# Attention and mixture-of-experts block on eight cores: inputs projected by halves of the contraction, stacks of the last two quads issued last, and the last quad's row maxima added by a product

## Chip, cores, metric

The kernel runs on all 8 cores of one Trainium2 chip. The time is device microseconds of the slowest core; a trace is one execution recorded by the hardware profiler, shown for its slowest core (core 5 before). Engines: PE is TensorE (PEld its weight loads), DVE VectorE, ACT ScalarE, POOL GpSimd; SP issues DMAs and does no arithmetic. The cores don't talk to each other.

## What is computed

A post-LN transformer block on x of shape (4, 1024, 256), 16 heads of 16:

```
qkv = x @ w_qkv.T + b_qkv ; scores = q*scale @ k.T + block mask (own block, or block 0 of 24)
x = layernorm(x + softmax(scores) @ v @ w_out.T + b_out)
shared = sum of 2 MLPs (256 -> 512 -> 256, silu)
routed = top-8 of 64 experts (256 -> 64 -> 256, silu), gates renormalised
x = layernorm(x + routed + shared)
```

## The kernel before

Core 2b+h has batch row b and half of its queries: 512 query tokens (4 tiles of 128), all 1024 tokens as keys. Every float32 operand is split in an f16 high part and an f16 low part; a product is three f16 products (high*high, low*high, high*low), accumulated in PSUM. ACT makes the high parts (`input_high`, L456), DVE the low parts (`input_low`, L608).

**Inputs.** SP issues in this order: `wa` columns of the keys (256 KB), first half of the tokens `xk` (512 KB), the bias rows (2 x 10.5 KB, after a memset), second half of `xk` (512 KB), the three other blocks of `wa` (256 KB each), then router weights, b2 and hidden biases (L354 to L363). A load holds both 128-row halves k of the contraction of 256, so a projection starts when a whole block is there. The bias rows are split by POOL (L404 to L408), after POOL's two memsets.

**Projections.** Six of them (`PROJECTIONS`): keys of pair 0 for both halves of the tokens, queries of pair 0, the same for pair 1. PE's products are L891, with the bias product L897 at the end of each. ACT evicts the high part (keys `kh` L462; queries L466, in two copies under a head mask), DVE the low part (L614, L619; in the trace the queries' parts lie in `xk`). Values follow, by halves of a token tile (`half_values`, the products at L881), eviction L470.

**Stacks.** The 16 heads are four quads of four. For a quad the score product has 96 rows of contraction: key high, low, high against query high, high, low. DMAs inside SBUF lay these out: `ks` for keys (L339), `qz` for queries (L348), in four groups (`STACK_GROUPS`): 0 is quad 0 pair 0, 1 is quad 0 pair 1, 2 is quad 1 (both pairs), 3 is quads 2 and 3. A group is three key DMAs and three query DMAs. SP issues the keys of group 0 and the queries of all groups; POOL issues the keys of groups 1 to 3, ahead of its load of the second group of FFN weights (`graw`, L400, 1 MB) and its work on the first (L433 to L439).

**Maxima and scores.** Rows 96 and 97 of the stack are a constant (`SROW`, keys) against minus the row maximum of the query, high and low part, so that the score product comes out with its maximum subtracted. For each quad PE makes 12 score tiles for maxima (L964, L968), DVE reduces them (L652), PE transposes the maxima (L976, L978), DVE makes high and low part (L660, L663, L665: `mrh`, which lies in `braw`, and `mrl`), and SP copies them into `qz` with two DMAs (L373). The first score product of a quad (`scores`, L1011) waits for them (`s_row`). Six steps of scores per quad, each with an exponential on ACT (L493) and, by twos, the values (L1022). PE's order is written out: all 24 maxima of quads 0 and 1, then one step of scores and nearly two maxima in turn, so scores of quad q run beside maxima of quad q+2. DVE's order is that of the ring entries (maxima, rows, `normalize`, features).

After quad 3: output projection, LN 1, and the FFN (40 chunks, products at L881) from about 98 us to the end.

## Time and profile before

| | us |
|---|---|
| median of 3 runs (212.29, 213.65, 213.69) | 213.65 |
| the profiled execution, its own time | 211.48 |
| span of its slowest core, 5 (others 205.4 to 208.8) | 209.7 |
| PE busy | 177.5 (85%) |
| DVE, ACT, POOL busy | 121.1, 107.2, 79.2 |
| share of the chain that ended last: PE, DMA, DVE | 68%, 19%, 6% |

The chain is followed back from the last instruction to what released each step. A DMA in it is time in which the core's last finisher waited for a transfer. PE's busy time is modelled and no measure of its pace; the spacing of the starts is.

### The profile page before, as it was taken

The page shows a single profiled execution, that of the slowest core. Times are in us where ns is not written, and L with a number is a line of the kernel's source. Part 1 is how long each engine was busy: PE and PEld are TensorE (multiplying, and loading weights), DVE is VectorE, ACT ScalarE, POOL GpSimd, SP SyncE. Part 2 cuts the span into 40 slices and gives each one's busy share as a digit, 9 for nine tenths or more (in the row PEclk, how much of TensorE's full clock was granted, in tenths as well). Part 3 has the DMA queues.
Part 4 walks back from the last instruction along what each step waited for, and adds up shares of the span by engine and source line. Part 5 has one row for each costly group of instructions (what it writes and reads, how often), then busy time and mean ns, then how long its engine had stood idle before and what let it go on. Part 6 is the DMA issues. An engine that isn't in the chain of part 4 may idle for free.

```text
span 209.7 us, 4151 instructions; the slowest of 8 cores (205.4 to 209.7 us)
## 1 busy us (share of the span) xinstructions
PE 177.5 (85%) x1684; PEld 118.3 (56%) x1684; DVE 121.1 (58%) x252; ACT 107.2 (51%) x165; POOL 79.2 (38%) x103
## 2 busy tenths in 40 slices
PE   0379955197998948998999999999999999999990
PEld 0025643073555534677767666666666666666680
DVE  5234876089879430166675327769778644444474
ACT  3245511006564825656995446766667544444452
POOL 8982699399999999940000000000000000000000
PEclk9999999679999996999999999999999999999999
DMA  5863499990605050504000399994763600000002
GB/s 146 174 229 135 105 183 213 213 254 4 206 0 205 0 206 2 202 17 186 3 0 0 47 227 210 210 232 131 248 131 71 129 0 3 0 0 3 0 0 100
DMA packets 9002, 23.21 MB, mean 111 GB/s; under 512 B 1348, under 2 KB 3140, under 8 KB 7704
## 3 DMA queue, kind: packets, MB, share of 16 engines
q1 hardware_dynamic: 7352, 13.19, 28.1%
q0 software_dynamic: 1632, 9.77, 15.4%
q8 instruction: 13, 0.21, 0.4%
q14 instruction: 5, 0.04, 0.1%
HBM read 19.11 MB, written 0.66 MB: 94 GB/s over the span
## 4 chain that ended last, share of the span: by engine, by line
PE 68%; DMA 19%; DVE 6%; SPq 2%; ACT 2%; issue 2%; DVEq 0%; ACTq 0%
PE ps L881 52%; DMA qz<-mrl 9%; DMA qz<-xk 6%; PE ps L891 5%; DMA xk<-x_keys 4%; PE ps L1011 3%; PE ps L1022 2%; SPq L348 1%; DVE mx L652 1%; PE ps L897 1%; PE ps L1161 1%; PE ps L964 1%; SPq L373 1%; DVE xk L619 1%; DVE ps L660 1%
## 5 line engine op out<-in xcount | busy, mean ns | idle before, releaser
L881 PE MATMUL ps<-gh,probs 128*128 128x256 f16 x320 | 54.4, 273 | 0.0
L881 PE MATMUL ps<-xh,gh 128*128 128x512 f16 (+1 forms) x172 | 47.8, 364 | 0.7 <-ACT xh L505 0.7
L537 ACT ACTIVATE wa<-ps,bcol 128x512 f32<-128x512 f32 x40 | 27.3, 686 | 34.1 <-PE ps L881 34.1
L881 PE MATMUL ps<-gl,probs 128*128 128x256 f16 x160 | 43.6, 273 | 0.0
L881 PEld LDWEIGHTS ps<-gh,probs 128*128 128x128 f16 x320 | 31.3, 98 | 11.3
L493 ACT ACTIVATE probs<-ps 128x1024 f32<-128x1024 f32 (+1 forms) x24 | 21.9, 952 | 15.5 <-PE ps L1011 15.5
L439 POOL TENSOR_TENSOR gl<-graw,gh 128x512 f16<-128x512 f32 x24 | 26.9, 1145 | 0.0
L652 DVE TENSOR_REDUCE mx<-ps 128x2 f32<-128x512 f32 x32 | 20.3, 679 | 10.3 <-PE ps L964 10.2
L881 PE MATMUL ps<-xh,gl 128*128 128x512 f16 (+1 forms) x86 | 24.3, 364 | 0.0
L881 PEld LDWEIGHTS ps<-xh,gh 128*128 128x128 f16 x172 | 16.6, 98 | 11.2 <-ACT xh L505 1.2
L767 DVE TENSOR_TENSOR probs<-xk,probs 128x512 f16<-128x512 f32 x32 | 21.9, 684 | 0.1
L548 ACT ACTIVATE probs<-xk 128x512 f16<-128x512 f32 x32 | 19.9, 623 | 3.2 <-DVE xk L762 3.2
L964 PE MATMUL ps<-ks,qz 128*128 128x256 f16 x64 | 11.9, 292 | 9.7 <-DMA qz<-xk 7.7
L762 DVE TENSOR_TENSOR xk<-wa,qz 128x512 f32<-128x512 f32 x16 | 11.1, 691 | 14.4 <-ACT wa L537 14.4
L1011 PE MATMUL ps<-qz,ks 128*128 128x64 f16 (+2 forms) x176 | 13.9, 226 | 5.0 <-DMA qz<-mrl 5.0
L881 PEld LDWEIGHTS ps<-gl,probs 128*128 128x128 f16 x160 | 15.7, 98 | 1.8
L433 POOL TENSOR_SCALAR graw<-graw 128x512 f32<-128x512 f32 x24 | 14.1, 618 | 3.5 <-DMA graw<-w_ffn 3.4
L436 POOL TENSOR_SCALAR gh<-graw 128x512 f16<-128x512 f32 x24 | 14.1, 607 | 0.0
L891 PE MATMUL ps<-xh,wah 128*128 128x512 f16 (+2 forms) x20 | 5.5, 371 | 10.0 <-ACT xh L456 10.0
L881 PEld LDWEIGHTS ps<-xh,gl 128*128 128x128 f16 x86 | 8.4, 98 | 8.9
L470 ACT ACTIVATE vs<-ps 128x512 f32<-128x512 f32 x4 | 2.4, 598 | 21.0 <-PE ps L881 21.0
L1011 PEld LDWEIGHTS ps<-qz,ks 128*128 128x128 f16 x176 | 8.6, 99 | 7.5 <-DMA qz<-mrl 5.9
(148 smaller groups left out, 258.3 us busy)
## 6 DMA issues: line engine op xcount, KB each, us to landing
graw<-w_ffn POOLq DMA_DIRECT2D x8, 1024.0 KB, 6.4
qz<-gate_rows SPq DMA_DIRECT2D x8, 512.0 KB, 7.4
ks<-gate_rows SPq DMA_DIRECT2D x4, 512.0 KB, 17.1
graw<-w_ffn SPq DMA_DIRECT2D x2, 1024.0 KB, 6.8
wa<-w_attn SPq DMA_DIRECT2D x4, 256.0 KB, 7.9
xk<-x_keys SPq DMA_DIRECT2D x2, 512.0 KB, 6.3
qz<-xk SPq DMA_DIRECT2D x3, 256.0 KB, 12.7
ks<-kh POOLq DMA_DIRECT2D x2, 256.0 KB, 7.2
```

Of the source, the lines that this page charges most:

```text
L433: pool.tensor_scalar(src[:, cols], src[:, cols], SW, 1.0, ALU.mult, ALU.mult).then_inc(s_split, 1)
L436: pool.tensor_scalar(high[:, cols], src[:, cols], 1.0, 1.0, ALU.mult, ALU.mult).then_inc(s_split, 1)
L439: pool.tensor_tensor(low[:, cols], src[:, cols], high[:, cols], ALU.subtract).then_inc(s_split, 1)
L493: act.activation(probs[unit % 2][:, 2 * c:2 * c + 2, 0:w], ps[:, score_bank(n, 0):score_bank(n, 0) + 2, 0:w], ACT.Exp, scale=HD**-0.5 / SQ ...
L537: act.activation(hs[c % 4], ps[:, c % U_BANKS, :], ACT.Silu, bias=bcol[:, c:c + 1], scale=1.0 / (SX * SW)).then_inc(s_silu, 1)
L548: act.activation(hh[c % 4], hc[c % 4], ACT.Copy).then_inc(s_hh, 1)
L652: dve.reduce_max(dst, src, axis=AX.X).then_inc(s_free, 1)
L767: dve.tensor_tensor(hl[c % 4], hc[c % 4], hh[c % 4], ALU.subtract).then_inc(s_hl, 1)
L881: last = pe.matmul(dst, s, m, start=start and n == 0, stop=stop and n == len(terms) - 1, skip_group_check=skip)
L891: pe.matmul(ps[:, n, dst], (wah, wal)[a][:, k, col0:col0 + 128], (xh, xl)[b][:, k, tokens], start=start and a == b == k == 0, stop=False, ...
L964: last = pe.matmul(ps[:, bank, 256 * (t % 2):256 * (t % 2) + 256], qz[:, q, c, e, TB * t:TB * t + TB], keys, start=True, stop=True)
L1011: last = pe.matmul(ps[:, score_bank(n, e), dst:dst + w], ks[:, q, c, TB * i:TB * i + TB], qz[:, q, c, e, src:src + w], start=True, stop=True)
```

## The change

1. Inputs: five loads on SP instead of six, each of one half k for the columns of keys and queries (`wa` 256 KB, `xk` 512 KB for k = 0, the same for k = 1), then the value and output columns of `wa` for both k (512 KB). ACT and DVE split `xk` by halves of the tokens (128x512). PE runs the k = 0 products of all six projections, then k = 1 with the bias products. ACT makes the high part of the value columns ahead of its first eviction; the output columns (`OUT_STEP`) come after the values on ACT, and on DVE after the last quad's rows.
2. The bias rows, router weights, b2 and hidden biases are issued by ACT, ahead of its work. POOL zeroes only rows 96 to 127 of `ks`, splits the bias right then, and issues the first `graw` load without waiting for `xk`; the memset of `qz` comes after. SP no longer waits for POOL ahead of the stacks. The high parts of router weights and b2 move from DVE to ACT, the low parts on DVE to the place after the last rows.
3. SP issues the keys of group 3 after the queries of group 2 (POOL issued them before), then the queries of group 3.
4. Quad 3 has no row DMAs: DVE writes its maxima to `last_rows` (high in rows 0 to 15, low in rows 32 to 47), and PE adds them after the score products, by products of 48 rows of contraction whose stationary operand is one column of `row_pick` (SROW at one high and one low row) repeated 128 times.

```diff
-        INPUT_SPLITS = [(True, 1), (False, 0), (False, 1), (True, 0), (True, 2), (True, 3)]
+        INPUT_LOADS = [(True, 0, slice(0, 2 * D)), (False, 0, slice(0, L)), (True, 1, slice(0, 2 * D)),
+                       (False, 1, slice(0, L)), (True, slice(0, KD), slice(2 * D, 4 * D))]
+        INPUT_SPLITS = [(0, slice(0, 2 * D)), (1, X_HALF[0]), (1, X_HALF[1]), (2, slice(0, 2 * D)),
+                        (3, X_HALF[0]), (3, X_HALF[1]), (4, W_COLS[2]), (4, W_COLS[3])]
...
-            sp.wait_ge(s_pool, 2)
             stack_keys(sp, 0, s_stk[0])
             for group in range(len(STACK_GROUPS)):
+                if group == len(STACK_GROUPS) - 1:
+                    stack_keys(sp, group, s_stk[group])
                 stack_queries(sp, group, s_stk[group])
-            for q in range(NQ):
+            for q in range(NQ - 1):
                 sp.wait_ge(s_free, ring_index("rows", q) + 1)
...
-            pool.wait_ge(s_x[1], 16)
             load_group(0)
...
-            for group in range(1, len(STACK_GROUPS)):
+            for group in range(1, len(STACK_GROUPS) - 1):
                 stack_keys(pool, group, s_key[group])
             load_group(1)
...
-            for step in range(4):
+            act.wait_ge(s_bzero, 1)
+            for j in range(2):
+                act.dma_start(braw[64 * j:64 * j + 2, :], bias_rows).then_inc(s_blo, 16)
+            act.dma_start(rwraw, router_w).then_inc(s_small, 16)
+            act.dma_start(b2raw, b2).then_inc(s_small, 16)
+            act.dma_start(bcol[:, :], hidden_bias).then_inc(s_small, 16)
+            for step in range(VALUE_STEP + 1):
                 input_high(step)
...
                     max_rows(q, r)
+                    if q == NQ - 1:
+                        input_low(OUT_STEP)
+                        small_lows()
...
+                if q == NQ - 1:
+                    if s == 0:
+                        pe.wait_ge(s_free, LAST_ROWS + 1)
+                        pe.wait_ge(s_rpick, 2)
+                    for e in range(2):
+                        for i, dst, src, w in SCORE_PRODUCTS[u]:
+                            for j in range(0, w, TB):
+                                width, (t, col) = min(w, TB), divmod(src + j, TB)
+                                row = 4 * (2 * c + e) + t
+                                last = pe.matmul(ps[:, score_bank(n, e), dst + j:dst + j + width],
+                                                 row_pick[:, row:row + 1].to_broadcast([48, 128]),
+                                                 last_rows[:, col:col + width], start=False, stop=True,
+                                                 skip_group_check=True)
```

SP's queue before, from the second query DMA of group 1 to the rows of quad 0 (`xk` holds the queries' parts, L348 the query stacks, L373 the rows):

```order
L348 DMA qz<-xk 32x1024
L348 DMA qz<-xk 32x1024 [waits qk_low]
L348 DMA qz<-xk 32x2048 [waits qk_high]
L348 DMA qz<-xk 32x2048
L348 DMA qz<-xk 32x2048 [waits qk_low]
L348 DMA qz<-xk 32x2x2048 [waits qk_high]
L348 DMA qz<-xk 32x2x2048
L348 DMA qz<-xk 32x2x2048 [waits qk_low]
L373 DMA qz<-braw 1x16x128 [waits ring_read]
L373 DMA qz<-mrl 1x16x128
```

and in the changed kernel (L353 the query stacks, L344 the key stacks, L369 the rows):

```order
L353 DMA qz<-xk 32x2048
L353 DMA qz<-xk 32x2048 [waits qk_low]
L344 DMA ks<-kh 32x2x2048 [waits qk_high]
L344 DMA ks<-kh 32x2x2048
L344 DMA ks<-kl 32x2x2048 [waits qk_low]
L353 DMA qz<-xk 32x2x2048 [waits qk_high]
L353 DMA qz<-xk 32x2x2048
L353 DMA qz<-xk 32x2x2048 [waits qk_low]
L369 DMA qz<-braw 1x16x128 [waits ring_read]
L369 DMA qz<-mrl 1x16x128
```

Three DMAs of 256 KB have come in ahead of the first rows on SP's queue; they have left POOL's.

PE before, from the transposes of features to the values of quad 3's first step:

```order
L994 MATMUL ps<-ident,kl 128x128 [waits ring_read]
L994 MATMUL ps<-ident,kl 128x128 x3
L1011 MATMUL ps<-qz,ks 128x512 [waits probabilities_ready,max_rows_loaded3]
L1011 MATMUL ps<-qz,ks 128x512
L1011 MATMUL ps<-qz,ks 128x512 [waits probabilities_ready]
L1011 MATMUL ps<-qz,ks 128x512
L1022 MATMUL ps<-probs,vs 17x64 [waits probabilities_ready]
```

and in the changed kernel (L1030 the scores, L1043 the added products, L1056 the values):

```order
L1013 MATMUL ps<-ident,kl 128x128 [waits ring_read]
L1013 MATMUL ps<-ident,kl 128x128 x3
L1030 MATMUL ps<-qz,ks 128x512 [waits probabilities_ready]
L1030 MATMUL ps<-qz,ks 128x512
L1043 MATMUL ps<-last_rows,row_pick 128x128 [waits row_pick_ready,ring_read]
L1043 MATMUL ps<-last_rows,row_pick 128x128 x7
L1030 MATMUL ps<-qz,ks 128x512 [waits probabilities_ready]
L1030 MATMUL ps<-qz,ks 128x512
L1043 MATMUL ps<-last_rows,row_pick 128x128 x8
L1056 MATMUL ps<-probs,vs 17x64 [waits probabilities_ready]
```

The wait for the row DMAs is gone from the first product, and eight small products follow each of the two first steps (ten each of the four others, 56 in all).

## Rows read from the trace of the kernel before

**Rows 1.** Chain of waits: start us, us, what.

```profile
3.02 7.75 DMA xk<-x_keys
...
28.39 12.81 DMA qz<-xk
...
45.33 4.00 DMA qz<-mrl
...
73.65 5.79 DMA qz<-mrl
```

**Rows 2.** Windows: us, busy per engine (count), granted PE clock, DMA share, GB/s.

```profile
6.30:10.80 4.50, 1.87 (x4) 0.44 (x4) 1.23 (x1) 1.06 (x2) 4.24 (x4) 1.00 0.93 211
...
25.90:31.00 5.10, 2.70 (x34) 1.98 (x34) 4.23 (x10) 0.60 (x1) 5.07 (x10) 1.00 0.99 186
31.00:36.00 5.00, 3.09 (x33) 2.10 (x33) 3.41 (x6) 0.60 (x1) 5.00 (x7) 1.00 1.05 200
36.00:41.20 5.20, 0.00 (x0) 0.00 (x0) 0.00 (x0) 0.00 (x0) 2.05 (x3) 0.70 1.03 232
41.20:46.00 4.80, 4.76 (x36) 3.58 (x37) 3.52 (x8) 0.00 (x0) 4.29 (x8) 0.62 1.03 205
```

**Rows 3.** Timeline of the first 25 us: start us, us, engine line op, idle before.

```profile
6.33 1.06 ACT L456 ACTIVATE xh<-xk 128x1024 f16<-128x1024 f32 x1 [1.93 <-DMA xk<-x_keys]
...
12.73 1.06 PE L891 MATMUL ps<-xh,wal 128*128 128x512 f16 x2
...
13.59 1.06 PE L891 MATMUL ps<-xl,wah 128*128 128x512 f16 x2
...
19.23 0.59 PE L891 MATMUL ps<-xl,wah 128*128 128x512 f16 x2
...
19.67 0.38 PE L897 MATMUL ps<-ones,bpair 128*128 128x512 f16 x1
...
22.72 0.38 PE L897 MATMUL ps<-ones,bpair 128*128 128x512 f16 x1
...
24.33 0.28 PE L881 MATMUL ps<-wal,xh 128*128 128x128 f16 x2
...
24.44 1.41 DVE L619 SCALAR_TENSOR_TENSOR xk<-ps,hm,xk 128x512 f16<-128x512 f32 x2 [0.75 <-ACT xk L466]
24.44 0.22 PE L881 MATMUL ps<-bpair,ones 128*128 128x128 f16 x1
```

**Rows 4.** DMAs issued in 32.8 to 33.0, and in 37.8 to 38.0: KB each, us to landing.

```profile
qz<-xk SPq DMA_DIRECT2D x1, 256.0 KB, 13.3
...
graw<-w_ffn POOLq DMA_DIRECT2D x1, 1024.0 KB, 10.4
```

**Rows 5.** Timeline from 31 us to the first scores.

```profile
31.09 0.61 PE L964 MATMUL ps<-ks,qz 128*128 128x256 f16 x4 [0.77 <-DMA qz<-xk]
...
31.52 2.48 DVE L652 TENSOR_REDUCE mx<-ps 128x2 f32<-128x512 f32 x4 [1.35 <-PE ps L964]
...
33.92 1.01 DVE L652 TENSOR_REDUCE gx<-ps 128x1 f32<-128x384 f32 x2
...
41.24 1.03 PE L964 MATMUL ps<-ks,qz 128*128 128x256 f16 x4 [6.94 <-DMA qz<-xk]
...
48.65 0.35 PE L968 MATMUL ps<-ks,qz 128*64 128x384 f16 x2 [0.24 <-DVE mx L652]
...
49.37 0.60 PE L1011 MATMUL ps<-qz,ks 128*128 128x512 f16 x2 [0.36 <-DMA qz<-mrl]
```

**Rows 6.** Timeline around quad 3's first scores.

```profile
72.80 0.28 DVE L665 SCALAR_TENSOR_TENSOR mrl<-ps,braw 16x128 f16<-16x128 f32 x1
...
73.96 0.42 DVE L678 TENSOR_TENSOR kl<-ps,rc 128x256 f32<-128x256 f32 x1
...
75.25 0.66 PE L994 MATMUL ps<-ident,kl 128*128 128x128 f32 x4
...
79.48 1.89 PE L1011 MATMUL ps<-qz,ks 128*128 128x512 f16 x4 [3.57 <-DMA qz<-mrl]
```

More of the change, by code:

```diff
@@ L883, in parts, with products @@
                 return last
-            def products(n, tokens, dst, terms, start):
+            def products(n, k, tokens, dst, terms, start):
                 is_key, c, _ = PROJECTIONS[n]
@@ L889, in products, with projection @@
                 for a, b in terms:
-                    for k in range(KD):
-                        pe.matmul(ps[:, n, dst], (wah, wal)[a][:, k, col0:col0 + 128], (xh, xl)[b][:, k, tokens],
-                                  start=start and a == b == k == 0, stop=False, skip_group_check=True)
+                    pe.matmul(ps[:, n, dst], (wah, wal)[a][:, k, col0:col0 + 128], (xh, xl)[b][:, k, tokens],
+                              start=start and k == 0 and a == b == 0, stop=False, skip_group_check=True)
+            def projection(n, k, terms, start=False):
+                if PROJECTIONS[n][0]:
+                    products(n, k, X_HALF[PROJECTIONS[n][2]], ALL, terms, start)
+                else:
+                    for i, (tokens, dst) in enumerate(((slice(0, HALF), slice(0, HALF)),
+                                                       (slice(TB, TB + HALF), slice(HALF, TB)),
+                                                       (slice(2 * TB, TB + Q), slice(TB, Q)))):
+                        products(n, k, tokens, dst, terms, start and i == 0)
             def bias_product(n):
@@ L911, in _ @@
             bias_product(0)
[L912 to L924 removed]
+            pe.wait_ge(s_low, 6)
+            for n in range(1, len(PROJECTIONS)):
+                projection(n, 1, HIGHS_MOVING + LOWS_MOVING)
                 bias_product(n)
@@ L1000, in scores @@
                 u, c = s // 2, s % 2
-                if s == 0:
+                if s == 0 and q < NQ - 1:
                     pe.wait_ge(s_row[q], 2 * 16)
@@ L1196, in _ @@
                 shared_bias(t)
[L1197 removed]
+            pe.wait_ge(s_sml, 2)
             for t in range(NT):
```

132 lines of the change are left out of this document (65 added, 67 removed).

## Prediction

> **What bounds the kernel now.** I read the chain of waits first, then the windows, then the timelines at the places that the diff touches. After 98 us the chain is PE alone, and the change leaves that stretch as it is, so all is decided ahead of it. There the chain hangs on four transfers: the second half of the tokens (7.75 us, landing at 10.77), the query stacks of group 2 (issued 28.39, landing 41.2), the rows of quad 0 (landing 49.33) and the rows of quad 3 (5.79 us) [rows 1]. In 25.9 to 46 the DMA engines are full all the time (share 0.99 to 1.05) at 186 to 232 GB/s [rows 2]: 0.95 + 1.00 + 1.21 + 0.98 = 4.1 MB. SP's last stack (group 3) is issued at 32.6 and lands 13.3 us later, at 45.9 [rows 4]. The landings on SP follow the order of issue: group 2's last at 41.2 [rows 1], group 3's last at 45.9 [rows 4]. The reader should see that PE and DVE stand still in 36.0 to 41.2 while the transfers run [rows 2].
>
> **Part 1, inputs by halves.** PE's first product needs 768 KB as before; ACT now splits 128x512 instead of 128x1024 first, so it is ready some 0.5 us earlier (half of 1.06, from 6.33 [rows 3]): about 6.9. The k = 0 products are 6 x 3 x 512 columns, 18 full products. At the lower clock two take 0.86 us (starts at 12.73 and 13.59), at the higher one 0.44 (19.23 and 19.67) [rows 3]: 7.7 us or 3.9 us. Before, the stream was torn by the wait for the second half of the tokens; now it isn't, and part of it will run at the higher clock: I take its end at 13.5 (11 to 14.7). The k = 1 tokens are the last 0.26 MB of 1.54 MB instead of 1.28 MB, which at 211 GB/s [rows 2] is 1.2 us more than 10.77, and 0.2 MB of small inputs now run beside them: landing at 12 to 13, just about when PE is free. Then six times three products and a bias product at 0.216 us: 5.2 us, and 0.3 for the low parts: the last projection ends at 19.0 instead of 23.1 [rows 3]. From there to DVE's last query part was 25.86 - 23.1 = 2.75 us [rows 3], giving 21.8. ACT must split the value columns ahead of its first eviction, and POOL's first 1 MB of FFN weights now leaves at about 9.5 instead of 12.3, into the input loads: I add 0.6. So t0, where the last stacks can leave, goes from 25.9 to 22.4: -3.5 us. Bounds: 21.0 (no collision) and 25.9 (all eaten).
>
> **Part 2, order of the stacks.** What must move between t0 and group 3's landing is the same as before: group 1's last parts, groups 2 and 3, the second MB of FFN weights and a part of the third. That took 45.9 - 25.9 = 20.0 us. I keep the 20.0: group 3 lands at 42.4. The third MB is issued earlier (POOL's queue is three DMAs shorter); before, it landed at 37.74 + 10.4 = 48.1 [rows 4], 2.2 us behind group 3, so going first it may push group 3 by about as much, and a queue free of POOL's three stacks may gain as much. What moves is group 2: nothing of group 3 is ahead of it or beside it. Before it, from t0, there are about 1.0 MB of stacks and at worst 1 MB of weights: 2.0 MB at 0.2 MB/us is 10 us, so 32.4 at the latest, against 41.2.
>
> The maxima of quad 0's second half are 2.48 + 1.01 = 3.5 us of DVE [rows 5], starting when group 1 lands (t0 + 5.2 as before, 31.09 [rows 5]): done at 31.1. Quad 1's maxima then start by 32.4 and take 49.0 - 41.2 = 7.8 us of PE (41.24 to 48.65 + 0.35 [rows 5]): done at 39.3 to 40.2. The wait of 6.94 us of PE at 41.24 [rows 5] is gone. What is late next: the first scores wait for the rows of quad 0. These are ready at about 35, but their DMAs stand on SP's queue behind all of group 3, and landings on that queue came in order. So they land at 42.4 + 0.5 = 42.9. First scores at 42.9 instead of 49.37 [rows 5]: -6.5 us. It is not the sum of the two waits removed, because the first wait only moves from the stacks of quad 1 to the rows.
>
> PE stands idle for some 3 us ahead of 42.9. Before, the idle 36 to 41.2 left the clock at 0.62 in the 4.8 us after it [rows 2], there beside DVE's maxima. Now it would fall beside scores and maxima together, which need more of PE: +1.2 us (0 to 2.4, half of 4.8).
>
> Everything from the first scores to the end of quad 2 keeps its distances: the rows of quads 1 and 2 are still two DMAs each, with group 3 then landed.
>
> **Part 3, quad 3.** Before, PE had its work done at 75.9 (75.25 + 0.66) and waited 3.57 us for the rows; DVE had them ready at 73.08 [rows 6]. That wait goes: -3.57. The four score products after it took 1.89 us at the lower clock, against 4 x 0.216 + 0.08 = 0.95 without an idle stretch ahead: -0.94. Added are 56 products of 128 or 64 columns: 2 x (8 + 10 + 10). Products of 128 columns start in the stream of values two per 0.11 us (24.33 to 24.44 [rows 3]), 0.055 us each: 56 x 0.055 = +3.1 us. They stand on PE's path, since six exponentials are only about 6 us. Net -1.4. Bounds: the price cannot be below zero, so -4.5 at best; at the top stands the full duration of one product, 0.22 us [rows 3], 12.3 us. I take 0.055, since the added ones have the same form except for 48 rows and a repeated column.
>
> Here the Trainium skill speaks against the row: "TensorE: Matmul & The Clock Gate", section "Back-to-back issue gap", gives about 81 ns per product of 128 columns in a sustained stream of weight loads and products. By it the 56 would cost 4.5 us and quad 3 would be level (0.0) instead of -1.4. The trace shows 55 ns in [rows 3], and I stay with it.
>
> **What is hidden.** DVE gets three low parts behind the last rows: one of 512 columns, 0.7 us (half of the 1.41 in [rows 3]), and two of 128 and 256, together about as much: 1.4 us, 73.1 to 74.5. `normalize` (ending at 74.38 before [rows 6]) then ends at 75.2, and PE asks for it at 75.25: covered with nothing to spare; without that cover it costs up to 1 us. DVE loses the same work ahead of its first maximum, where it now waits for stacks anyway. ACT gets some 2 us (five small operations, an estimate from the widths) between its last values and its first exponential, where in the new order it has the wait for quad 0's rows. ACT's five DMA issues stand ahead of its first split; that of the tokens begins at 6.33 [rows 3], and until then it has 4 us for them.
>
> **Sum** against the execution's own 211.48: -6.5 + 1.2 - 1.4 = -6.7, so 204.8. The three runs lie 0.8 to 2.2 above that execution; with 1.5 for that, 206.3.
>
> **Rivals.** (a) The rows of quad 0 don't wait for group 3, or group 3 is through sooner. For it: in 36 to 41.2 the rate was 232 GB/s, above the rest [rows 2], and a 4 KB pair could slip in. Against: the order of landings. First scores then at 39.3, when DVE is done, with no idle stretch: -10.1 - 1.4 = -11.5: 200.0, or 201.5 on the scale of the runs. The Trainium skill, "DMA: Bandwidth & Descriptors", section "Queues, rings and completion order", has each DMA engine take turns between the queues that have work, a packet at a time. With equal turns for SP and POOL, SP's 2.0 MB from t0 would need 4.0 MB of traffic, 18.2 us at 0.22 MB/us, and group 3 would land at 40.6: a time between this rival and the forecast. (b) The first MB of FFN weights, no longer held back, and the small inputs eat the gain of part 1: ACT, which takes its work in order, stands at the value columns, the evictions start later and t0 stays at 25.9. For it: the input loads are limited by rate (share 0.93 in 6.3 to 10.8 [rows 2]). Then the rows land at 46.4: -3.0 + 1.2 - 1.4 = -3.2: 208.3, or 209.8. (c) The other side: the 56 products don't overlap their weight loads (a column repeated 128 times) and cost 0.22 us each [rows 3]: +12.3 - 4.5 = +7.8 in quad 3, with -5.3 from the rest +2.5: 214.0, or 215.5. It decides from (5.3 + 4.5)/56 = 175 ns per product; only the isolated duration speaks for it, the pace of every stream against. (d) The change doesn't do what it says: with everything on SP's queue, group 3 and the rows behind it land no earlier than before (49.3), POOL's weight loads going first as in 31 to 41.2, where SP landed only 0.38 MB. Then only -1.4 is left and the earlier maxima wait: 210.1, or 211.6.
>
> **Chances.** Forecast 0.56, (a) 0.19, (b) 0.14, (c) 0.04, (d) 0.07. The range leaves out (c), most of (d) and what lies below (a): 200.8 to 210.8. About 1% (2.1 us) is what a measurement of this kernel can tell from no change. Faster by more than that (below 211.5): forecast, (a), (b) and part of (d), 0.88. Within 1%: 0.08. Slower: 0.04.
>
> **What would show it.** Right: the last projection ends near 19 instead of 23.1; quad 1's maxima start at 29 to 32 with no long wait; PE's longest wait is in front of the first scores, put down to the row DMA, ending at 41 to 44; quad 3's first scores start at PE's last feature transpose with no DMA wait, and the quad has 56 products more at about 55 ns. Wrong: first scores before 40 (rival a) or after 45 (b, d); evictions on ACT waiting for `wa` (b); added products spaced over 100 ns apart (c); DVE's `normalize` keeping PE waiting at the features.

## The result

The changed kernel is slower: 220.13 us (median of five runs, 217.51 to 239.52) against 212.67 of the kernel before in the same session, a ratio of 1.026, with a 95% interval of [1.019, 1.033]; whether it is more than 2% slower stays open. A ratio, here and below, is taken from those executions alone in which neither die (cores 0 to 3, cores 4 to 7) is slower than the other at a lower clock and the time is within 1.5% of the kernel's fastest (here 218.38 and 217.51), so it need not be the quotient of the medians, and where none is given too few were left. The forecast was 206.3, range 200.8 to 210.8, with 0.04 on slower. The profiled execution took 218.38. Its first view is the one of the cores: span and mean granted clock of each.

```profile
core 0: 205.0 us, clock 0.972
core 1: 207.3 us, clock 0.972
core 2: 216.6 us, clock 0.933
core 3: 204.2 us, clock 0.980
core 4: 206.0 us, clock 0.969
core 5: 209.2 us, clock 0.971
core 6: 205.2 us, clock 0.969
core 7: 204.1 us, clock 0.970
```

Seven cores are at or below those of before (205.4 to 209.7); one stands 7 to 13 us above them. In each of the five runs one or more cores stand at 215 us or over, and not the same ones. The time of a kernel is that of its slowest core, so something that hits one core in eight decides it. Two questions follow: what holds that core, and why the others have gained only 2.3 us (median of the eight cores: 207.9 before, 205.6 after) and not 6.7.

**The core that is late.** The timeline of core 2 around quad 3's first scores, where [rows 6] stood before:

```profile
70.26 0.28 DVE L669 SCALAR_TENSOR_TENSOR last_rows<-ps,last_rows 16x128 f16<-16x128 f32 x1
70.41 1.71 POOL L432 TENSOR_SCALAR gh<-graw 128x512 f16<-128x512 f32 x2
...
70.57 1.07 DVE L618 SCALAR_TENSOR_TENSOR wal<-wa,wah 128x512 f16<-128x512 f32 x1
...
71.57 5.16 DVE L634 SCALAR_TENSOR_TENSOR rwl<-rwraw,rwh 128x128 f16<-128x128 f32 x1
...
72.09 4.48 POOL L435 TENSOR_TENSOR gl<-graw,gh 128x512 f16<-128x512 f32 x4
76.65 0.41 DVE L636 SCALAR_TENSOR_TENSOR braw<-b2raw,braw 128x256 f16<-128x256 f32 x1
...
77.27 0.42 DVE L683 TENSOR_TENSOR kl<-ps,rc 128x256 f32<-128x256 f32 x1
...
77.84 1.09 PE L1013 MATMUL ps<-ident,kl 128*128 128x128 f32 x4 [5.05 <-DVE kl L683]
```

The low part of the router weights, a 128x128 operation, takes 5.16 us. It ends 0.16 us after the end of POOL's four subtractions (72.09 + 4.48 = 76.57). Behind it stands `normalize` (L681, L683), and PE's feature transposes wait 5.05 us for that. The same stretch on core 0, where the three low parts fall beside POOL's other operations:

```profile
68.62 2.92 POOL L429 TENSOR_SCALAR graw<-graw 128x512 f32<-128x512 f32 x4
...
69.35 1.09 DVE L618 SCALAR_TENSOR_TENSOR wal<-wa,wah 128x512 f16<-128x512 f32 x1
70.37 0.69 DVE L634 SCALAR_TENSOR_TENSOR rwl<-rwraw,rwh 128x128 f16<-128x128 f32 x1
70.99 0.83 DVE L636 SCALAR_TENSOR_TENSOR braw<-b2raw,braw 128x256 f16<-128x256 f32 x1
...
72.58 0.63 PE L1013 MATMUL ps<-ident,kl 128*128 128x128 f32 x4 [1.02 <-DVE kl L683]
```

There they take 2.6 us together and PE waits 1.02. So 4.0 us of core 2's loss is the wait. The windows of core 2 show the rest (columns as in [rows 2]):

```profile
70.00:75.00 5.00, 2.79 (x72) 2.01 (x64) 4.93 (x4) 2.23 (x3) 5.00 (x6) 1.00 0.14 56
75.00:80.00 5.00, 2.16 (x9) 1.29 (x10) 3.66 (x6) 0.00 (x0) 4.67 (x8) 0.51 0.31 98
80.00:85.00 5.00, 5.00 (x68) 3.29 (x67) 0.38 (x1) 2.64 (x3) 5.00 (x7) 0.50 0.28 115
85.00:90.00 5.00, 5.00 (x41) 2.83 (x41) 0.00 (x0) 2.05 (x2) 2.20 (x3) 0.50 0.32 95
90.00:95.00 5.00, 5.00 (x126) 4.37 (x126) 0.68 (x2) 1.67 (x3) 0.00 (x0) 0.79 0.29 118
```

From quad 3's first scores to the first transpose of the output block it needs 16.6 us, where the other seven need 10.7 to 10.8: 5.9 us more, and with the wait 9.9 of the 11.0 us by which core 2 is over the median.

**The other cores.** Core 0 stands for them. From the timeline, SP's DMAs of quad 0's rows, the first scores, and quad 3's scores with the new products:

```profile
33.80 0.57 SPq L369 DMA_DIRECT2D qz<-braw  x1
...
34.41 1.96 SPq L369 DMA_DIRECT2D qz<-mrl  x1
...
44.96 1.03 PE L1030 MATMUL ps<-qz,ks 128*128 128x512 f16 x2 [6.86 <-DMA qz<-mrl]
...
73.05 0.59 PE L1030 MATMUL ps<-qz,ks 128*128 128x512 f16 x2
73.58 0.62 PE L1043 MATMUL ps<-last_rows,row_pick 48*128 48x128 f16 x8
74.13 0.60 PE L1030 MATMUL ps<-qz,ks 128*128 128x512 f16 x2
```

And those DMAs, KB each and us from issue to landing; the last line is the last query stack of group 3, issued at 30.6:

```profile
qz<-braw SPq DMA_DIRECT2D x1, 4.0 KB, 8.7
qz<-mrl SPq DMA_DIRECT2D x1, 4.0 KB, 10.5
...
qz<-xk SPq DMA_DIRECT2D x1, 256.0 KB, 13.0
```

The wait of 6.94 us for quad 1's query stacks [rows 5] is gone, as forecast. The wait for quad 0's rows has taken its place, and it ends at 44.9 here, not at 42.9. The last stack of group 3 landed just ahead of them, at 30.6 + 13.0 = 43.6. The median first scores of the eight cores went from 49.1 to 45.9: 3.2 us, where the forecast had 6.5.

### The profile page after: what moved, and what is told of

Its sections match the earlier page's. It is cut to its first block, busy times and chain, and to the rows that moved or that the text cites. A ratio compares the mean times of both kernels' runs of the same rounds, so it can differ in the third digit from the quotient of the medians.

```text
span 216.6 us, 4264 instructions; the slowest of 8 cores (204.1 to 216.6 us)
## 1 busy us (share of the span) xinstructions
PE 186.0 (86%) x1740; PEld 125.3 (58%) x1740; DVE 129.0 (60%) x254; ACT 108.9 (50%) x171; POOL 77.9 (36%) x100
## 4 chain that ended last, share of the span: by engine, by line
PE 75%; DMA 11%; DVE 8%; ACT 1%; SPq 1%; issue 1%; DVEq 0%; ACTq 0%
PE ps L889 50%; PE ps L1030 6%; PE ps L1056 5%; DMA qz<-xk 4%; PE ps L898 4%; DMA qz<-mrl 3%; DMA xk<-x_keys 3%; PE ps L983 2%; DVE rwl L634 2%; PE ps L1043 2%; DVE xk L629 1%; SPq L353 1%; PE ps L987 1%; PE ps L1195 1%; PE ps L1004 1%
## 5 line engine op out<-in xcount | busy, mean ns | idle before, releaser
L889 PE MATMUL ps<-gl,probs 128*128 128x256 f16 x160 | 43.6, 273 | 0.0
L889 PEld LDWEIGHTS ps<-xh,gh 128*128 128x128 f16 x172 | 16.6, 98 | 11.2 <-ACT xh L514 1.2
L1030 PE MATMUL ps<-qz,ks 128*128 128x64 f16 (+2 forms) x176 | 16.4, 244 | 3.3 <-DMA qz<-mrl 3.3
L983 PE MATMUL ps<-ks,qz 128*128 128x256 f16 x64 | 12.4, 306 | 6.5 <-DMA qz<-xk 5.3
L432 POOL TENSOR_SCALAR gh<-graw 128x512 f16<-128x512 f32 x24 | 14.6, 629 | 0.0
L898 PE MATMUL ps<-xh,wah 128*128 128x512 f16 (+2 forms) x20 | 6.0, 345 | 9.0 <-ACT xh L452 9.0
L1030 PEld LDWEIGHTS ps<-qz,ks 128*128 128x128 f16 x176 | 10.2, 108 | 5.4 <-DMA qz<-mrl 3.5
L1056 PE MATMUL ps<-probs,vs 128*17 128x64 f32 (+2 forms) x352 | 13.3, 295 | 0.0
```

What stands on the lines that cost most here:

```text
L432: pool.tensor_scalar(high[:, cols], src[:, cols], 1.0, 1.0, ALU.mult, ALU.mult).then_inc(s_split, 1)
L889: last = pe.matmul(dst, s, m, start=start and n == 0, stop=stop and n == len(terms) - 1, skip_group_check=skip)
L898: pe.matmul(ps[:, n, dst], (wah, wal)[a][:, k, col0:col0 + 128], (xh, xl)[b][:, k, tokens], start=start and k == 0 and a == b == 0, stop=F ...
L983: last = pe.matmul(ps[:, bank, 256 * (t % 2):256 * (t % 2) + 256], qz[:, q, c, e, TB * t:TB * t + TB], keys, start=True, stop=True)
L1030: last = pe.matmul(ps[:, score_bank(n, e), dst:dst + w], ks[:, q, c, TB * i:TB * i + TB], qz[:, q, c, e, src:src + w], start=q < NQ - 1 or ...
L1056: last = pe.matmul(ps[32 * g:32 * g + HD + 1, SUMS, dst:dst + w], vs[:, i, 4 * q + g, :], probs[unit % 2][:, g, src:src + w], start=u == 0 ...
```

## The experiments

Theory A: DVE's three low parts, which the change puts between the last rows and `normalize`, are held by POOL's work on the FFN weights, and that alone makes the kernel slower. Theory B: something else is late (landings of the rows, ACT's DMA issues, price of the products). In what follows e1, f1 and so on are the kernels; every median stands beside that of before on the same chip.

**e1: the low parts early.**

```diff
@@ DVE, ahead of the first maximum
             for n in range(6):
                 qk_low(n)
+            input_low(OUT_STEP)
+            small_lows()
@@ DVE, ring: kind == "rows"
                     max_rows(q, r)
-                    if q == NQ - 1:
-                        input_low(OUT_STEP)
-                        small_lows()
```

On ACT the high parts that they need go ahead of the four value evictions.

> The three DVE operations with two SBUF inputs (low parts of the output columns, router weights, b2) stand ahead of the maxima, as in the kernel before, and their ACT high parts ahead of the values; nothing else differs from the changed kernel. Theory A (DVE and POOL share a port into SBUF; behind the last rows these operations meet POOL's splits, and once in some executions one is held for four of POOL's two-input operations, 5 us, on one core): no DVE operation over 1.3 us near 70 us, no core far above the others (all within 5 us), PE's feature transposes start about 1 us earlier on the other cores too, time 206 to 209. Rival B (the slow core comes from somewhere else, the clock or the chip): one core in most executions still stands 6 us or more above the median of the cores, time 216 to 220.

Measured: 210.66 (before 213.03), ratio 0.990 [0.986, 0.993]. No core is late; the eight spans are 204.6 to 208.5, and the three operations take 0.68, 0.28 to 0.38 and 0.42 us. Theory A holds for the slowdown: moving three operations turns 2.6% slower into 1.0% faster. What B names can only be why the gain is small.

The time is a little above what was expected. The median start of quad 1's maxima on DVE went from 31.6 to 35.8 us, and the median first scores are at 49.0, where they were before the change (49.1). The three operations, 1.3 us together, now stand ahead of the maxima, but they are only a part of it: on four cores PE waited 4.8 to 5.8 us for quad 1's query stacks, and why those landed later than in the changed kernel wasn't followed.

**e7: POOL's subtraction with one input** (it leaves out the low parts of the FFN weights: a scaled copy stands in their place).

```diff
-                    pool.tensor_tensor(low[:, cols], src[:, cols], high[:, cols], ALU.subtract)
+                    pool.tensor_scalar(low[:, cols], src[:, cols], 2.0**-12, 1.0, ALU.mult, ALU.mult)
```

> POOL's low part of the FFN weights is made by an operation with one SBUF input (the source times a constant) instead of two, so the low parts are wrong numbers; the changed kernel otherwise, DVE's three operations still behind the last rows. Theory A in its sharp form (it is POOL's two-input operation that holds the port over several operations): no DVE operation above 1.3 us, time 206 to 209, like e1. A blunter form (any POOL stream holds it): 5 us stalls of L634 on some core as in the changed kernel, time 216 to 220. POOL's stream is also shorter by 4 x 0.5 us a group, so its loads go earlier.

Measured: 219.41 (six executions: one at 213.39, in which no core is over 211.6, the others at 217.5 to 221.8). Core 7 of the profiled one:

```profile
73.79 4.87 DVE L634 SCALAR_TENSOR_TENSOR rwl<-rwraw,rwh 128x128 f16<-128x128 f32 x1
73.83 2.37 POOL L429 TENSOR_SCALAR graw<-graw 128x512 f32<-128x512 f32 x4
...
76.17 2.35 POOL L432 TENSOR_SCALAR gh<-graw 128x512 f16<-128x512 f32 x4
...
78.58 0.41 DVE L636 SCALAR_TENSOR_TENSOR braw<-b2raw,braw 128x256 f16<-128x256 f32 x1
```

It needs no POOL operation with two inputs: here eight of one input, one behind the other, held DVE to their end.

**e2: quad 0's rows on ACT's own queue.**

```diff
-            for q in range(NQ - 1):                       # SP
+            for q in range(1, NQ - 1):
@@ ACT, ahead of the exponentials
+            act.wait_ge(s_free, ring_index("rows", 0) + 1)
+            for j, part in enumerate((mrh, mrl[:, :])):
+                act.dma_start(qz[KROWS + j:KROWS + j + 1, 0, :, :, :], part).then_inc(s_row[0], 16)
```

> The two row DMAs of quad 0 are issued by ACT instead of SP; nothing else differs from the changed kernel. Theory (they land late because they stand behind group 3's six DMAs on SP's queue): they land within 5 us of their issue, the first scores of the cores move from 44.4 to 49.6 down to 39 to 43, and the wait ahead of them shrinks from 3.3 to 8.8 us to under 2; the maxima of quad 2 then wait for group 3 instead. Rival (the transfers are slow because all DMA engines are full, whatever the queue): still 7 us or more to landing and first scores where they are. The slow core at DVE's low parts stays in both, so the time of the slowest core moves by 0 to -4.

Measured: 218.98 (one execution of six at 211.43, the others at 217.8 to 221.4), first scores at 43.5 to 51.9, median 47.3. On ACT's queue nothing stands ahead of the rows, and yet on seven cores they took 7.0 to 8.8 us (on core 5, which issued them last at 44.25, 2.5). So a place behind group 3 is not needed to make them late; whether it adds to their lateness in the changed kernel this run doesn't say. On two of the eight cores the rows landed ahead of group 3's last stack, which never happened on SP's queue.

The late core is there too, by another of the three operations: on core 1 (span 216.4) the low part of b2 (128x256, otherwise 0.41 us) took 5.28 us, and PE waited 5.39.

**e5: the small inputs back on SP**, the bias rows behind the second load, the other three behind the last.

```diff
@@ SP, loop over INPUT_LOADS
+                if n == 1:
+                    sp.wait_ge(s_bzero, 1)
+                    for j in range(2):
+                        sp.dma_start(braw[64 * j:64 * j + 2, :], bias_rows).then_inc(s_blo, 16)
+            sp.dma_start(rwraw, router_w).then_inc(s_small, 16)
...
@@ ACT
-            act.dma_start(rwraw, router_w).then_inc(s_small, 16)
...
```

> The bias rows, router weights, b2 and hidden biases are issued by SP again (bias after the second load, the others after the fifth) instead of ACT; nothing else differs from the changed kernel. Theory (ACT's issues, up to 3.4 us for one on cores 1 and 5, hold its function table load and first split): ACT's first split starts below 5 us on every core, the token split at about 6.3 to 7.8, and on the cores that had the long issue DVE's last query part ends 1.5 to 3 us earlier. Rival (the tokens land late anyway): the first token split moves by less than 0.5 us. The slow core at DVE's low parts stays, so the time of the slowest core moves by 0 to -3.

Measured: 220.31, ratio 1.036 [1.028, 1.043]. Four cores have an `rwl` of 5.16 to 5.17 us and spans of 214.5 to 218.4; the other four are at 202.3 to 206.2, with a median of 204.3 against 205.2 of the seven in the changed kernel. ACT's issues are a small part of it, and only on some cores. Core 5 of the changed kernel is one of them; the start of its ACT:

```profile
3.13 3.44 ACTq L473 DMA_DIRECT2D rwraw<-router_w  x1
...
8.95 1.28 ACT L452 ACT_TABLE_LOAD   x1 [8.95 <-issue]
10.25 0.63 ACT L452 ACTIVATE wah<-wa 128x512 f16<-128x512 f32 x1
```

The first split starts at 10.25 us there and on core 1 at 10.0, at 6.6 to 7.8 on the other six, and at 3.9 to 4.6 in e5. The last query part ends at 21.5 to 24.7 in e5 (median 23.0) and at 21.5 to 25.8 in the changed kernel (22.7): the two late cores gain, the median core doesn't.

**f1 to f4, all on top of e1**, so that no core is held by the low parts. f1 brings quad 3's rows by two DMAs as before, without the products; f2 has e5's edit; f3 lets SP issue quad 0's rows ahead of group 3:

```diff
@@ f1
-            for q in range(NQ - 1):
+            for q in range(NQ):
...
-                if s == 0 and q < NQ - 1:
+                if s == 0:
@@ f3
-            for group in range(len(STACK_GROUPS)):
-                if group == len(STACK_GROUPS) - 1:
-                    stack_keys(sp, group, s_stk[group])
+            for group in range(len(STACK_GROUPS) - 1):
                 stack_queries(sp, group, s_stk[group])
             for q in range(NQ - 1):
+                if q == 1:
+                    stack_keys(sp, len(STACK_GROUPS) - 1, s_stk[-1])
+                    stack_queries(sp, len(STACK_GROUPS) - 1, s_stk[-1])
```

f4: POOL issues the second and third MB of FFN weights only when quad 0's rows have landed:

```diff
-            load_group(1)
             for g in range(POOL_GROUPS):
                 split_group(g)
@@ split_group
                 pool.wait_ge(s_split, done + 3 * NP)
+                if g == 0:
+                    pool.wait_ge(s_row[0], 2 * 16)
+                    load_group(1)
```

> Base is e1 (low parts of the output weights, router and second bias ahead of the maxima); here quad 3 gets its rows by two DMAs again, as quads 0 to 2, and the 56 products are gone. If the product costs 0.081 us in a stream, the 56 cost 4.5 us and what they save is the wait for the rows (3.6 us and less where the last scores come earlier) with its low clock (0.9): the time is then that of e1 within 1 us. If the product costs 0.055 us as predicted, this kernel is 1.4 us slower than e1. If the repeated column or the 48 rows cost more than 0.1 us each, it is 1 to 3 us faster than e1.

> Base is e1; the five small inputs are issued by SP again and not by ACT. If ACT's DMA issues (up to 3.4 us for one of them, with its function table loaded only behind them) hold back the first split, t0 (the end of DVE's last query part) falls below 24 us on all cores, and the time falls by 0.5 to 3 us against e1 (207.5 to 210). If the first split is bound by the transfers alone, nothing changes (within 0.5 us of e1).

> Base is e1; on SP the rows of quad 0 are issued ahead of the stacks of group 3 (quads 2 and 3), not behind. If the rows are late because group 3's bytes fill the DMA engines or the queue ahead of them, they land within 5 us of their issue, and the first scores start at 39 to 42 us instead of 46.4 to 50.1; group 3 then lands at 46 or later, and quad 2's maxima, which stand beside quad 0's scores, may wait instead: time 206 to 212. If the rows are late because of the FFN weights on POOL's queue, their transfer still takes over 8 us.

> Base is e1; POOL issues the second and third MB of FFN weights only when the rows of quad 0 have landed. If these 2 MB beside the stacks are what keeps group 3 and the rows behind it, the rows land 5 to 9 us sooner (first scores at 39 to 43 us instead of 46.4 to 50.1) and the time falls by 2 us or more unless POOL, which now splits its weights later, becomes late for the FFN. If the stacks alone fill the queue, the first scores stay at 46 to 50.

Measured against before (212.46): f1 211.32, 0.985 [0.981, 0.990]; f2 210.21, 0.988 [0.983, 0.993]; f3 217.81, 1.024 [1.020, 1.027]; f4 212.3, 0.998 [0.994, 1.002].
- f1 is level with e1 (the intervals overlap). That says nothing about the price of the products, since f1 trades them for a wait. The traces give both terms. With products, quad 3 takes 10.7 us from its first scores to the output block (all cores of e1, seven of the changed kernel); without them it takes 8.1 (seven cores of f1): the 56 products cost 2.6 us. The wait for quad 3's rows is 0.3 to 3.0 us in f1, median 1.3; before it was 1.8 to 3.6, and the expectation had reckoned with 3.6. Core 0 of e1, then core 1 of f1:

```profile
75.99 0.59 PE L1029 MATMUL ps<-qz,ks 128*128 128x512 f16 x2
...
86.73 0.31 PE L1066 MATMUL ps<-ident_sw,xh 128*64 128x128 f16 x4
```

```profile
77.83 1.04 PE L1029 MATMUL ps<-qz,ks 128*128 128x512 f16 x4 [1.59 <-DMA qz<-mrl]
...
85.96 0.31 PE L1064 MATMUL ps<-ident_sw,xh 128*64 128x128 f16 x4
```

- f2 is level with e1 in time, though its cores reach down to 202.7. What holds its slowest core wasn't followed.
- f3: ahead of group 3 the row takes 3.2 to 4.0 us on five cores and 6.0 to 7.4 on three, against 7.3 to 12.1 in the changed kernel; the median first scores are at 41.9, but PE then waits 13.7 us on core 2 for the query stacks of quads 2 and 3, with the clock at 0.64 in 50 to 60 us. It was expected to be at most as slow as before and is 2.4% slower. Rows and stacks can't both go first.
- f4: first scores at 42.6 to 45.3 instead of 46.4 to 50.1, the median 5.8 us earlier, with a row taking 5.8 to 9.4 us instead of 7.2 to 13.0. So the 2 MB of weights beside the stacks matter. The time didn't follow. Core 0 shows where it went:

```profile
87.03 4.48 POOL L435 TENSOR_TENSOR gl<-graw,gh 128x512 f16<-128x512 f32 x4
...
87.30 4.24 DVE L742 SCALAR_TENSOR_TENSOR nmr<-mv,rstd 128x1 f32<-128x1 f32 x1
91.57 0.56 ACT L533 ACTIVATE probs<-ps,nmr,rstd 128x256 f32<-128x256 f32 x1 [4.50 <-DVE nmr L742]
```

The same thing at another place: an operation on one element per partition, in the layer norm, held for 4.24 us until POOL's run ends. It is so on five cores, and on all eight the sum over `ident` (L758) takes 2.8 to 4.8 us.

**f5 to f8, on top of e1.** The DMA engines of e1's core 0 stood at a share of 0.00 in 13 to 16 us. f5 puts the first two MB of weights there and holds the third:

```diff
             pool.wait_ge(s_pool, 1)
+            pool.wait_ge(s_in[3], 16)
+            load_group(0)
+            load_group(1)
             pool.wait_ge(s_blo, 2 * 16)
             split_bias(slice(0, B_OUT), 0)
-            load_group(0)
...
                 pool.wait_ge(s_split, done + 3 * NP)
+                if g == 0:
+                    pool.wait_ge(s_row[0], 2 * 16)
```

f6 is f5 without the last two lines. f7 is f5 with e5's edit. f8 is e1 with the move of group 3's key stacks undone:

```diff
@@ SP
-                if group == len(STACK_GROUPS) - 1:
-                    stack_keys(sp, group, s_stk[group])
@@ POOL
-            for group in range(1, len(STACK_GROUPS) - 1):
+            for group in range(1, len(STACK_GROUPS)):
                 stack_keys(pool, group, s_key[group])
```

> Base is e1; POOL issues the first two MB of FFN weights as soon as the second half of the tokens has landed (about 12 us, in e1 at 13.2 to 16.7 and about 27), where the DMA engines of e1 stood at a share of 0.00 in 13 to 16 us, and the third MB only when the rows of quad 0 have landed. If bytes beside the stacks are what delays group 3 and the rows, first scores start at 41 to 45 us on all cores (46.4 to 50.1 in e1), POOL is not late for the FFN as it was in f4, and the time is 204 to 208. If stacks and rows need their time whatever runs beside them, it stays at 209 to 211.

> As f5 but the third MB leaves as soon as its buffer is free (about 35 us), beside group 3. By the theory of bytes, first scores between those of f5 and e1 (43 to 48) and the time 206 to 210; a time equal to f5's says that one MB beside group 3 costs nothing.

> f5 with the five small inputs issued by SP instead of ACT. From f2 (209.6 to 202.7 span, median the same as e1's) no more than 0.5 us either way is expected of the time; if ACT's issues are a cost on the way to t0, 1 us or more faster than f5.

> Base is e1 with the move of group 3's key stacks undone: POOL issues them beside groups 1 and 2, as before the change. If that move is what lets quad 1's maxima start early, they start at 36 to 41 us instead of 31 to 37, and the first scores, which wait for the rows behind all stacks anyway, stay within 1 us of e1's: time within 1 us of e1. If the move delays the rows (its bytes all on one queue), the first scores are 2 us or more earlier here and the time 208 or less.

Measured against before (212.92): f5 213.82, 1.004 [1.000, 1.008]; f6 208.76, 0.983 [0.978, 0.988]; f7 213.37; f8 215.4, 1.012 [1.005, 1.019]. In f5 one core, core 0, is at 212.2 and the other seven at 200.0 to 207.0. There `nmr` took 4.97 us, held to the end of POOL's subtractions, and ACT waited 5.24 us for it. In f7 the same operation took 4.97 us on core 6, the slowest (211.8).

f8 has this operation held for 2.6 to 4.3 us on four cores, while its first scores (46.8 to 50.3) are e1's. So my expectation for the move of group 3 can't be read from its time. Quad 1's maxima start at 37.3 on DVE (median; e1 35.8), so the move of group 3 makes no clear difference there either, and which part of the change brings quad 1's stacks earlier stays open. f6 is the fastest so far; no DVE operation of its profiled execution took over 0.75 us between 24 and 105 us.

**g1 and g5: one spare operation in the kernel before**, its result unused.

```diff
                 if r == ring_index("back", 0) + 2:
+                    dve.wait_ge(s_pool, 4)
+                    dve.tensor_tensor(spare[:, :], ident[:, :], ident[:, :], ALU.add).then_inc(s_spare, 1)
```

In g5 it is `dve.tensor_scalar(spare[:, :], ident[:, :], 2.0, None, ALU.mult)`.

> The kernel before with one DVE instruction added, which takes both inputs from SBUF and whose result nobody reads (128x128, some 0.3 us when left alone), behind the second maximum after quad 0's normalize: it starts at about 66.7 us on core 0, inside POOL's four subtractions (L439, 65.98 to 70.48). If such a DVE instruction is held until POOL's run of four is over, it takes 2 to 4.5 us on several cores and the kernel is 2 to 6 us slower than before. If the stalls of the changed kernel came from something else in it, it costs 0.3 us and no time.

> As g1 with the added instruction taking one input from SBUF instead of two. By the theory of the two inputs it takes 0.2 to 0.4 us on every core and the time is that of before within 0.5 us; if any DVE instruction that reads SBUF is held, it takes as long as in g1.

Measured against before (212.68): g1 212.28, 0.999 [0.995, 1.002]; g5 212.45, 0.999 [0.995, 1.002]. First g1, then g5, core 0:

```profile
65.43 4.49 POOL L441 TENSOR_TENSOR gl<-graw,gh 128x512 f16<-128x512 f32 x4
...
66.12 3.95 DVE L703 TENSOR_TENSOR spare<-ident 128x128 f32<-128x128 f32 x1
...
70.00 0.68 DVE L654 TENSOR_REDUCE mx<-ps 128x2 f32<-128x512 f32 x1
```

```profile
66.68 4.49 POOL L441 TENSOR_TENSOR gl<-graw,gh 128x512 f16<-128x512 f32 x4
...
67.32 3.94 DVE L703 TENSOR_SCALAR spare<-ident 128x128 f32<-128x128 f32 x1
```

On every one of the sixteen cores the spare operation took 3.5 to 4.9 us, ending within 0.2 us of POOL's run. So it needs nothing else of the change, and one input is enough. Two of my expectations fail here. One input doesn't help, and the 4 us cost the kernel nothing: from quad 2's first scores to the output block g1's cores need 19.4 us (median) and those of before 19.5. PE has the wait for quad 3's rows in that stretch anyway [rows 6], and that wait took the stall up: it was 1.8 to 3.6 us before, and in g1 it is gone on five cores and 0.7 to 2.0 us on three. The same stall costs 10 us behind the last rows and nothing 5 us earlier. So g1 shows the hold in the kernel before, and not its cost.

**g2 and g3: f5 and f7 with two operations rewritten.**

```diff
-                dve.scalar_tensor_tensor(nmr[:, t:t + 1], mv[:, t, 0:1], -1.0, rstd[:, t:t + 1],
-                                         ALU.mult, ALU.mult)
+                dve.tensor_scalar(nmr[:, t:t + 1], mv[:, t, 0:1], rstd[:, t:t + 1], -1.0,
+                                  ALU.mult, ALU.mult)
```

The sum of two pieces of the identity is two copies of 64 rows there.

> f5 with two small operations of DVE behind the projection written with one SBUF tensor instead of two: the mean times the reciprocal deviation (128x1, 4.97 us on core 0 of f5, from 91.62 to 96.59, the end of POOL's run) and the sum of two pieces of the identity (2.4 to 4.2 us on seven cores of f5). If these were held by POOL, no DVE instruction there takes over 1 us, all cores end at 200 to 207, and the time is 205 to 208 (f5 213.8). If a one-input DVE instruction is held just as well, it stays at 212 to 214.

> g2 with the five small inputs issued by SP instead of ACT, as in f7: 205 to 208 us too, and within 1 us of g2; every DVE instruction there under 1 us.

Measured: g2 207.6, ratio 0.972 [0.966, 0.979], spans 201.8 to 204.0; g3 208.46, 0.979 [0.975, 0.982]. `nmr` took 0.21 to 0.22 us on all cores of both. In none of the profiled executions did it start inside POOL's subtractions, only beside its other operations or none, so whether it would be held there stays open. The copies of the identity still are: the first of the two takes 2.2 to 3.3 us on all eight cores of g2 and 2.5 to 4.5 on all eight of g3, where little waits for them. g2 is the fastest kernel here. Its DMA engines on core 0, in 13 to 16, 31 to 36 and 36 to 41 us:

```profile
13.00:16.00 3.00, 3.00 (x20) 1.52 (x19) 0.95 (x1) 0.37 (x1) 2.83 (x3) 1.00 0.92 311
...
31.00:36.00 5.00, 4.10 (x42) 2.51 (x40) 4.91 (x11) 0.60 (x1) 5.00 (x6) 1.00 1.02 200
36.00:41.00 5.00, 3.00 (x28) 1.54 (x26) 4.62 (x9) 1.11 (x4) 0.54 (x1) 1.00 0.81 125
```

**g4: g2's moves of the weights and its rewritten operations in the kernel before; h1: g2 with f1's edit.**

> The kernel before with the moves of g2 that are no part of the change: the first two MB of FFN weights issued when the second half of the tokens has landed, the third when the rows of quad 0 have, and the two small operations of DVE with one input. If the gain of g2 (207.6, 2.8% under before) comes from the weights alone, this kernel is at 207 to 209 too; if the change's earlier maxima are needed for it, quad 1's maxima still wait for group 2 on SP's queue and it stays at 210 to 213.

> g2 with quad 3's rows brought by two DMAs again and without the 56 products. With 0.081 us a product they cost 4.5 us against a wait of up to 3.6 us and its low clock (0.9): level with g2 within 1 us, as f1 was with e1.

Measured against before (212.79): g4 212.48, 0.997 [0.993, 1.001]; h1 209.94, 0.981 [0.976, 0.987]. g4's last query part ends at 27.6 to 29.1 and quad 1's maxima start at 39.8 to 43.4: the weights alone bring nothing. g2's gain needs something of the change besides. h1 is 0.9% behind g2, which is about the error of that difference, so the products show no clear gain in time again. Quad 3 takes 8.14 us in h1 and 10.7 in g2, as in f1 and e1.

## Why the prediction was wrong

**The step that failed is "What is hidden".** It gave DVE's three low parts 1.4 us and said that without cover they cost "up to 1 us". On seven cores of the profiled execution that is about right (PE waits 0.65 to 1.08 us). On the eighth one operation of 0.3 us took 5.16, and the wait and the clock after it cost 10 us. The forecast priced them by half of a row of L619, whose first input is in PSUM, while the low parts read both inputs from SBUF; and it didn't look at what POOL does at 70 to 77 us (on core 5 before, its subtractions ended at 71.0 and began again at 76.5). It also weighed a mean core where the slowest of eight decides. It did name the sign, "DVE's `normalize` keeping PE waiting at the features", but at 1 us. e1 shows the cause by removing it; g1 shows the hold alone in the kernel before.

A sign of it was in the trace of before, on core 0, at 14 us, where the rows show neither operation:

```profile
13.27 2.49 POOL L408 TENSOR_TENSOR bpair<-braw,bpair 64x768 f16<-64x768 f32 x1
...
14.18 2.12 DVE L608 SCALAR_TENSOR_TENSOR wal<-wa,wah 128x512 f16<-128x512 f32 x1
```

On core 5 before the same low part took 0.68 us.

The Trainium skill, "SBUF — State Buffer", section "Who interferes with whom", states the mechanism: DVE and GpSimd share a pair of ports; a DVE instruction with two SBUF inputs contends with a GpSimd instruction that reads SBUF, and `tensor_scalar` can too, in its two-port modes. The traces agree: of the operations that began inside the subtractions those with two SBUF inputs, the `tensor_scalar` and the copy were held, those with an operand in PSUM were not (last section). The prediction had not weighed that rule, and it would have made this a rival on the slow side. As for its length, the hold in these traces lasts to the end of a whole run of POOL instructions (5.16 us over four).

**Part 1 (-3.5): direction right, size 1.1 off.** The median last query part went from 25.1 to 22.7, -2.4. PE's first product starts at 8.8 us (median; forecast 6.9). ACT's DMA issues were called hidden; on two cores they are not (first split at 10.0 and 10.25, last query part at 25.4 and 25.8). POOL's first MB was put at 9.5 us; it left at 13.6 to 18.3, since POOL waited for the bias rows.

**Part 2 (-6.5 + 1.2): half.** The maxima of quad 1 start at 31.6 (forecast: by 32.4), and the rows become the next wait, as said. They land at 44.3 to 49.5, median 45.8, instead of 42.9. What was wrong here is the speed of the transfers, not their order: group 3 landed at 43.2 to 48.3 (median 44.0, forecast 42.4), and the rows behind it on all eight cores, by 0.4 to 3.8 us (median 1.3, forecast 0.5). Part 1 accounts for little of it, as the last query part ended only 0.3 us behind the forecast's 22.4. A row took 7.3 to 12.1 us. On a queue of their own, with nothing ahead, both rows still took 7.0 to 8.8 us (e2). With fewer bytes under way they are quicker: 3.2 to 4.0 us a row on five cores of f3, where group 3 comes later, and with weights moved away (f4, g2) the median first scores come 5.8 and 5.3 us before e1's. How much of the lateness is the place behind group 3 and how much the load of the DMA engines isn't separated. The clock term was +1.2; the stretch from quad 0's to quad 1's first scores grew from 8.5 to 9.8, +1.3.

**Part 3 (-1.4): right within 0.2, where the low parts don't stand in it.** From quad 2's first scores to the output block the median was 19.5 us before; it is 18.3 in e1, -1.2. In the changed kernel it is 19.3 on seven cores: their wait of 0.65 to 1.08 us behind the low parts took most of it. The 56 products cost 2.6 us (10.7 less 8.1), 0.047 each, and not quite the forecast's 3.1. In the rows above, the line of eight products takes 0.62 us with the last of them 0.22, so they start 0.057 us apart, as in the forecast's 0.055; some 0.10 us go at each change between scores and products. The Trainium skill, "TensorE: Matmul & The Clock Gate", section "Back-to-back issue gap", gives about 81 ns for a product of 128 columns in a sustained stream. The measured spacing of 57 ns decides for the row that the forecast used. In the time the part isn't seen, since f1 and h1 without the products are level with e1 and g2: the rows' wait that the products replace is 1.3 us in f1 (median), less than in the kernel before.

Of the rivals, (a) falls with the first scores at 45.9, and so does (d), which had the first scores where they were before, at 49.3. By the prediction's own sign, first scores after 45, the median core stands with (b), whose rows land at 46.4; but its cause isn't there: on two cores t0 stays at 25.4 and 25.8, through ACT's DMA issues and not through the value columns, for which ACT waited 0.6 to 0.7 us. (c), the only one on the slow side, has products that cost 0.22 us; they cost 0.047. For the sum without the stall: core medians -2.3, e1 -1.0% (-2.2 us), against -6.7. (Forecast, (a) and (b) alone have chances of 0.89 together, so the 0.88 given with part of (d) is a slip.)

## What to carry to other kernels

Before an operation of DVE that works from SBUF alone is moved, look at what POOL does at its new place: beside a run of POOL instructions it can last as long as the run, and it costs that only where somebody waits for DVE. Where the slowest of eight cores is the metric, a stall on one core in eight is the time. And a small transfer beside large ones can be late even on a queue of its own (7.0 to 8.8 us for 4 KB here, 3.2 to 4.0 with less under way): look for empty stretches of the DMA engines to move the large ones to.

## What the runs showed of the hardware

POOL's subtractions (128x512) run four behind one another, 4.5 us. In the profiled executions of before, the changed kernel and every experiment but e7, between 24 and 115 us, these operations of DVE started inside the four, more than 0.7 us before their end:

```
operation of DVE                                  started   held to the   longest
                                                  inside    run's end       (us)
reduce_max from PSUM (three shapes)                2415          0          0.69
other, one input, in PSUM (six shapes)              613          0          0.69
two inputs, one of them in PSUM (seven shapes)      682          0          0.69
reciprocal or bn_aggr, SBUF to SBUF                  62          0          0.18
nmr, 128x1, two SBUF inputs                          15         15          4.33
identity sum, 128x16, two SBUF inputs                19         19          4.20
identity copy, 64x16, one SBUF input                 29         29          4.48
spare, 128x128, two SBUF inputs                       7          7          4.11
spare, 128x128, one SBUF input                        6          6          4.57
```

All 76 that are held end 0.02 to 0.15 us behind POOL's run. An operation that starts up to 0.5 us ahead of the four, in POOL's copies, can be caught as well (4.7 to 5.28 us). In e7 POOL's stream had one input throughout (4.87 us). Beside POOL's copies alone the low parts mostly took 0.69 and 0.83 us instead of 0.28 and 0.41: slowed and not held.

Not expected either: after a wait of 5 us TensorE's granted clock was 0.50 in 80 to 90 us of core 2, in which PE was busy throughout, and one DMA issue on ACT's queue took 3.44 us on core 5 and 3.12 on core 1.
